# Query rotation behind tile 7's division, narrower diagonal scores, and a last token tile in four pieces

**Profile.** The page is one execution under the profiler, slowest core; times in us unless marked ns, Lnnn a source line. Parts: engine busy times, 40 slices in busy tenths (PEclk is TensorE's granted clock), DMA queues, the critical chain, the costliest instruction groups (busy, mean ns, idle before and its releaser), DMA issues.

```text
span 2427.7 us, 37729 instructions; the slowest of 8 cores (2409.1 to 2427.7 us)
## 1 busy us (share of the span) xinstructions
PE 2350.1 (97%) x14720; PEld 1225.6 (50%) x14720; DVE 915.2 (38%) x1608; ACT 575.8 (24%) x749; POOL 92.0 (4%) x192
## 2 busy tenths in 40 slices
PE   4999999999999999999999899999999999999998
PEld 2444444444444444678777744444444444444443
DVE  7334465645555570555555366111110111001134
ACT  3000221212121101577677633110011101000002
POOL 1000000000000000100000000010000000000000
PEclk9999999999999999999999999999999999999999
DMA  9983422223232134944241643484434444344445
GB/s 234 177 110 80 135 87 92 85 75 98 66 96 83 44 83 115 227 121 126 90 123 71 158 136 108 80 146 72 85 70 79 78 70 87 74 88 75 78 87 208
DMA packets 95228, 254.57 MB, mean 105 GB/s; under 512 B 9040, under 2 KB 58320, under 8 KB 82640
## 3 DMA queue, kind: packets, MB, share of 16 engines
q0 software_dynamic: 24768, 102.77, 24.6%
q1 hardware_dynamic: 70288, 149.39, 19.9%
HBM read 300.23 MB, written 54.66 MB: 146 GB/s over the span
## 4 chain that ended last, share of the span: by engine, by line
PE 86%; DVE 5%; DMA 4%; SPq 2%; issue 2%; ACT 1%; DVEq 0%; ACTq 0%
PE psA L452 8%; PE psB L452 7%; PE psD L464 7%; PE psC L464 7%; PE psE L479 4%; PE psE L597 3%; PE psD L603 3%; PE psE L603 3%; PE psA L603 3%; PE psA L597 3%; PE psB L597 3%; PE psC L597 3%; PE psB L603 3%; PE psA L612 3%; PE psE L612 3%; PE psB L612 3%
## 5 line engine op out<-in xcount | busy, mean ns | idle before, releaser
L452 PE MATMUL psA<-lnT,wk_sb 128*128 128x512 bf16 x1024 | 235.3, 386 | 9.4 <-ACT lnT L656 5.9
L464 PE MATMUL psC<-wv_sb,lnT 128*128 128x512 bf16 x1024 | 233.1, 381 | 4.3 <-ACT vout L664 4.3
L464 PE MATMUL psD<-wv_sb,lnT 128*128 128x512 bf16 x1024 | 233.1, 381 | 3.0 <-ACT vout L664 3.0
L452 PE MATMUL psB<-lnT,wk_sb 128*128 128x512 bf16 x1024 | 229.5, 379 | 0.0
L452 PEld LDWEIGHTS psA<-lnT,wk_sb 128*128 128x128 bf16 x1024 | 101.2, 99 | 134.3 <-issue 17.9
L672 ACT ACTIVATE esb<-psB 128x1024 bf16<-128x1024 f32 x144 | 147.2, 1022 | 63.9 <-PE psB L493 63.7
L464 PEld LDWEIGHTS psC<-wv_sb,lnT 128*128 128x128 bf16 x1024 | 100.0, 98 | 123.6 <-issue 7.2
L464 PEld LDWEIGHTS psD<-wv_sb,lnT 128*128 128x128 bf16 x1024 | 100.2, 98 | 122.9 <-issue 5.8
L452 PEld LDWEIGHTS psB<-lnT,wk_sb 128*128 128x128 bf16 x1024 | 100.1, 98 | 120.3
L672 ACT ACTIVATE esb<-psA 128x1024 bf16<-128x1024 f32 x144 | 147.2, 1022 | 44.0 <-PE psA L493 43.6
L479 PE MATMUL psE<-lnq,wq_sb 128*128 128x512 bf16 x480 | 129.7, 381 | 1.1 <-ACT vout L664 1.1
(11 more groups left out here) (160 smaller groups left out, 2898.1 us busy)
## 6 DMA issues: line engine op xcount, KB each, us to landing
xt<-xk SPq DMA_DIRECT2D x24, 1024.0 KB, 6.0
gsb<-wg POOLq DMA_DIRECT2D x44, 512.0 KB, 7.0
usb<-wu POOLq DMA_DIRECT2D x44, 512.0 KB, 9.1
dsb<-wd POOLq DMA_DIRECT2D x44, 512.0 KB, 5.8
vsb<-v_scr SPq DMA_DIRECT2D x8, 2064.0 KB, 16.6
k_scr<-kout SPq DMA_DIRECT2D x128, 128.0 KB, 2.1
ksb<-k_scr SPq DMA_DIRECT2D x16, 1024.0 KB, 6.2
v_scr<-vout SPq DMA_DIRECT2D x117, 129.0 KB, 3.0
```

The source lines that it names most:

```text
L452: mm = pe.matmul(bank[ku % 4], wk_sb[:, i, dc, :], lnT[s % 2][:, dc, :], start=dc == 0, stop=dc == DC - 1)
L464: mm = pe.matmul(bank[4 + vu % 2], lnT[s % 2][:, dc, 128 * j:128 * (j + 1)], wv_sb[:, q, dc, :], start=dc == 0, stop=dc == DC - 1)
```

**Starting point.**

| what | us |
|---|---|
| median of 3 runs (lowest, highest) | 2427.92 (2420.33, 2430.08) |
| the profiled execution: its own time | 2429.27 |
| its span on the slowest core (all cores) | 2427.7 (2409.1 to 2427.7) |
| TensorE busy | 2350.1 (97%) |
| VectorE busy | 915.2 (38%) |
| ScalarE busy | 575.8 (24%) |
| attention, 983 to 1383: TensorE busy | 381.13 of 400.00 |
| attention, 983 to 1383: ScalarE busy | 288.87 of 400.00 |

**Reference program.**

```python
def attention(x):                     # 16 heads of 128, d_model 2048
    q, k, v = rope(heads(x @ Wq.T)), rope(heads(x @ Wk.T)), heads(x @ Wv.T)
    s = where(causal, q @ k.T / sqrt(128), -inf)
    return merge(softmax(s) @ v) @ Wo.T
def ffn(x):                           # 5632 inner columns
    hdn = silu((x @ gate_w.T) * gate_s) * ((x @ up_w.T) * up_s)
    return (hdn @ down_w.T) * down_s
x = x + layernorm(attention(layernorm(x)))      # x: 2 x 4096 x 2048
out = x + layernorm(ffn(layernorm(x)))
```

**Patch.** The second rotation of a head's queries is issued in group 14, behind the division of the tile with index 6 (the seventh), in place of group 13. A score product of a diagonal pair takes only the query columns from `32 * (kt - 4 * t)` on, but for the first two groups of the program. The last token tile's norm, sum and store are issued in four pieces of 512 columns.

```diff
--- before.py
+++ after.py
@@ -361,13 +361,19 @@
                 sp.dma_start(out=x2s[0][:], in_=x2_scr[0]).then_inc(x2s_ld[0], 16)
                 sp.dma_start(out=x2s[1][:], in_=x2_scr[1]).then_inc(x2s_ld[1], 16)
                 for t in range(8):
+                    if t == 7:
+                        for c in range(4):
+                            cols = slice(512 * c, 512 * (c + 1))
+                            sp.wait_ge(fin, 8 + c)
+                            sp.dma_start(out=out_h[t, :, cols], in_=x2s[1][:, cols]).then_inc(out_st[1], 16)
+                        continue
                     sp.wait_ge(fin, t + 1)
                     sp.dma_start(out=out_h[t], in_=x2s[t % 2][:]).then_inc(out_st[t % 2], 16)
                     if t + 2 < 8:
                         sp.wait_ge(out_st[t % 2], 16 * (t // 2 + 1))
                         sp.dma_start(out=x2s[t % 2][:], in_=x2_scr[t + 2]).then_inc(x2s_ld[t % 2], 16)
                 sp.wait_ge(out_st[0], 16 * 4)
-                sp.wait_ge(out_st[1], 16 * 4)
+                sp.wait_ge(out_st[1], 16 * 7)
 
             @block.gpsimd
             def _(pool):
@@ -490,9 +496,11 @@
                         pe.wait_ge(exp_done, b - 1)
                     for i in range(8):
                         t, kt = PAIRS[8 * g + i]
-                        mm = pe.matmul((psA, psB)[b % 2][:, 128 * i:128 * (i + 1)],
+
+                        lo = max(0, 32 * (kt - 4 * t)) if b >= 2 else 0
+                        mm = pe.matmul((psA, psB)[b % 2][:, 128 * i + lo:128 * (i + 1)],
                                        ksb[h % 2][:, 128 * kt:128 * (kt + 1)],
-                                       qT[h % 3][:, 128 * t:128 * (t + 1)], start=True, stop=True)
+                                       qT[h % 3][:, 128 * t + lo:128 * (t + 1)], start=True, stop=True)
                     mm.then_inc(sc_mm, 1)
 
                 def values(b):
@@ -701,8 +709,11 @@
                     act.wait_ge(d_scale, t + 1)
                     if t >= 1:
                         act.wait_ge(fin, t)
-                    act.activation(yd[:], vd[:, t, :], AF.Identity, scale=rs[0][:, 0:1], bias=rs[0][:, 1:2]
-                                   ).then_inc(d_norm, 1)
+
+                    for c in range(4 if t == 7 else 1):
+                        cols = slice(512 * c, 512 * (c + 1)) if t == 7 else slice(0, D)
+                        act.activation(yd[:, cols], vd[:, t, cols], AF.Identity, scale=rs[0][:, 0:1],
+                                       bias=rs[0][:, 1:2]).then_inc(d_norm, 1)
 
             @block.vector
             def _(dve):
@@ -795,8 +806,9 @@
                         copy_half(h - 1, 1)
                     if g == 8:
                         copy_half(h, 0)
-                    if h + 2 < H and g in (7, 13):
-                        rotate_queries(2 * (h + 2) + (g == 13))
+                    if h + 2 < H and g in (7, 14):
+
+                        rotate_queries(2 * (h + 2) + (g == 14))
                 finish(H - 1, 7)
                 copy_half(H - 1, 1)
 
@@ -859,8 +871,11 @@
                     dve.bn_aggr(mv[0][:], bst[t][:]).then_inc(d_var, 1)
                     scale_rows(0, d_root, t + 1, d_scale)
                     dve.wait_ge(x2s_ld[t % 2], 16 * (t // 2 + 1))
-                    dve.wait_ge(d_norm, t + 1)
-                    dve.tensor_tensor(x2s[t % 2][:], x2s[t % 2][:], yd[:], ALU.add).then_inc(fin, 1)
+                    for c in range(4 if t == 7 else 1):
+                        cols = slice(512 * c, 512 * (c + 1)) if t == 7 else slice(0, D)
+                        dve.wait_ge(d_norm, t + 1 + c)
+                        dve.tensor_tensor(x2s[t % 2][:, cols], x2s[t % 2][:, cols], yd[:, cols], ALU.add
+                                          ).then_inc(fin, 1)
 
     return nc
```

**After the run.** About level: a run takes 0.25% less time than it did.

| | before | after |
|---|---|---|
| median of 13 runs each, taken on the same chips, us | 2423.55 | 2418.66 |
| median of the runs that the ratio counts (11 and 9), us | 2423.0 | 2417.38 |
| ratio, 95% interval | | 0.9975, 0.9966 to 0.9985 |
| the profiled execution: its own time, us | 2429.27 | 2417.31 |
| its span on the slowest core (all cores), us | 2427.7 (2409.1 to 2427.7) | 2415.8 (2400.9 to 2415.8) |

The ratio leaves out runs in which one die was held at a lower clock. It stands for 6.0 us of 2423.55 (3.6 to 8.2): a little faster, within half a per cent. The two profiled spans differ by 11.9 us, more than that: each is a single execution, and chance delays lie in it (before, the eight cores alone lie 18.6 us apart); the two last lines of the table are the steadier reading.

The account below looks back on a forecast made before the run. The prediction saw TensorE waiting at each head's end and the tail lying on the path. Rotation, narrow scores and tail, 3 + 3 + 3 = 9 us, gave 2419 us, range 2408 to 2428.

Parts of the forecast that it names:

- The rotation: At each head's end, dividing before the second rotation removes TensorE's transpose wait; about 3 us of 9.7 us comes back.
- 0.2 us per head back: At a head's end, the wait moves to tile 7's mask, so only this much of the transpose wait is regained.
- The narrow scores: Diagonal score products lose 192 of 512 columns per tile; 10 us if time followed columns, counted as 3 us.
- The tail: Last token tile's norm, sum and store in pieces overlap, the sum ending near 2422.4; about 3 us, certainly on the path.
- The other side: Rotation holds tile 7's mask 0.6 us longer in 14 heads, narrow products save nothing: 2433 us; chance of slower 0.06.

**Why the time fell by 6 us, and where the prediction held.**

**The outcome.** The time was forecast at 2419 us (2408 to 2428), most likely within half a per cent; it came to 2418.66 us, a ratio of 0.9975 (0.9966 to 0.9985), or 6.0 us. The forecast had summed three equal terms, 3 + 3 + 3 = 9 us, below a three-run median of 2427.92; with more runs the kernel before stands at 2423.55. So part of the closeness is luck: a base some 4 us too high made up for a gain 3 us too large. Of the three terms one was wrong, one too small and one too large.

**The main cause: by the traces, the narrower diagonal scores give two thirds of the gain, the tail in pieces one third, and the moved rotation nothing.** A head with a rotation fell from 24.96 to 24.67 us, 0.29 us in each of 14 heads, 4.1 us; the tail fell by 2.1 us; together 6.2 us, against 6.0 by the runs. With the narrow scores alone the time fell by 0.22% (0.10 to 0.33) and a head to 24.61 us. With the tail in pieces alone the time fell by 0.17% (0.07 to 0.27), and the heads did not change. These intervals are too wide to settle the shares by themselves. With the rotation's move alone the ratio was 0.9992 (0.9980 to 1.0004) and a head took 24.95 us.

**The rotation (forecast 3 us, measured 0).** The mechanism was forecast rightly: dividing tile 6 first frees TensorE's transpose, but the rotation stays ahead of tile 7's mask in VectorE's queue, so the wait moves to the mask. The runs show it: 9.7 us of waiting before the transpose became 10.1 us of waiting for the mask with the move alone, and 11.6 us in the whole change. The step that failed is the size, "0.2 us per head back". It was read from a single head's end, the ninth, and that head was not typical:

```profile
1211.69 0.17 DVE L762 RECIPROCAL rc<-psC 128x1 f32<-128x1 f32 x1 [0.52 <-PE psD L510]
...
1212.53 0.22 PE L520 MATMUL psE<-ident_s,ctxk 128*128 128x128 bf16 x1 [1.02 <-DVE ctxk L765]
```

Its VectorE stood 0.52 us before the division, where other heads showed 0.17 us (why is not shown; it is so on every core); so the mask and the products behind it were 0.35 us late there already, and the wait before the transpose was about 1.0 us, the longest of the 14, against 0.69 us on average. In a typical head the last four products of tile 7 started 4.98 us behind the start of group 13's value products before, and 4.97 us behind it with the move alone. The total and the number of waits, 9.7 us in 14, would have told that the head was an outlier.

That the rotation ahead of the mask causes this wait was shown by shortening it: with its three products on a quarter of the columns, the mask started as soon as its exponential was done, the wait fell from 11.6 to 0.2 us, a head took 23.78 us, and the time was 12.9 us below the whole change. The other reading, that ScalarE's exponentials set the pace there and no shorter wait could help, is ruled out by that run; they become the limit at this place only once the wait is gone, and then take back 0.11 us a head. The trace shows VectorE taking its work in order, the mask 0.17 us behind the rotation's last step. The Trainium skill, page TensorE: Matmul & The Clock Gate, section Architectural detail: the array is 16× 32×32, not 1× 128×128, says that ScalarE and VectorE work strictly first in, first out; this trace agrees.

**The narrow scores (forecast 3 us, measured by the heads 4.9 alone and 4.1 in the whole change).** The doubt was whether a product with fewer columns costs less when its weight tile is loaded whole, and how many of the tiles lie on TensorE's path. Each tile that lay there gave 0.07 us, nearly the 0.08 us that its columns would make. Alone, five of eight tiles paid; of the others, two stood where ScalarE's exponentials set the pace, as the forecast feared of several, and one only lengthened the wait before the transpose. In the whole change four paid, because the one just ahead of the mask only lengthened the wait for it. So by the heads the move cost the narrow scores 0.06 us each, 0.8 us in 14; no run had the narrow scores and the tail without the move. The Trainium skill, page TensorE: Matmul & The Clock Gate, section Wait — 56ns, not 53.3ns?, gives columns over 2.4 GHz plus 2.5 ns a product, and never under about 25 ns. An estimate from that page of the Trainium skill for products of 128, 96, 64 and 32 columns against four of 128 is 0.071 us a tile; the 0.07 us measured here agrees, with a weight load for every product.

**The tail (forecast 3 us, measured 2.1).** It lay on the path, as forecast. Two terms were mis-sized. Four pieces of the norm took 2.93 us against 2.09 in one, so the sum could start only 0.91 us after the norm's start, not 0.6, and each piece of the sum took 0.70 us, not 0.65: the sum ended 0.77 us earlier, where 1.2 were forecast. From the end of the sum to the end of the span it was 2.8 us, against 2.5 forecast and 4.1 before.

**The other side.** The forecast's way to be slower, a mask held 0.6 us longer per head than the old wait with narrow products that save nothing, did not occur: with the move alone the wait for the mask was 0.72 us where the one before the transpose had been 0.69 us on average, and the narrow products did save.

**What to carry to other kernels.**

When one engine works through a queue in order and another waits for two things in it, reordering the two moves the wait unless the engine has time to spare between them: follow each waiter to the same later product before and after, and compare those two times. Size a repeated wait by its mean over all occurrences, never by one head of the timeline, and look at that head's neighbours for an odd gap. Cutting work into pieces overlaps it but pays a start per piece: here 0.28 us for each added piece of the norm and 0.17 us of the sum.

**What the runs showed of the hardware that was not expected.**

At attention's start TensorE waits 2.1 us for the first exponentials. On some cores its clock then halves for a few microseconds. The busy time by stretches of core 7, after (stretch, its length, busy time and count of TensorE, its weight loads, VectorE, ScalarE and GpSimd; granted clock, DMA share, GB/s):

```profile
968.00:970.00 2.00, 0.37 (x8) 0.40 (x9) 1.64 (x4) 1.99 (x3) 2.00 (x5) 1.00 1.03 305
970.00:972.00 2.00, 2.00 (x21) 1.60 (x19) 0.86 (x3) 1.31 (x2) 2.00 (x5) 0.65 0.97 328
972.00:974.00 2.00, 2.00 (x12) 1.16 (x11) 0.71 (x3) 1.02 (x1) 1.85 (x4) 0.50 0.90 237
974.00:976.00 2.00, 2.00 (x34) 1.76 (x32) 0.69 (x3) 1.02 (x1) 0.00 (x0) 1.00 1.00 201
```

The same place before, core 7:

```profile
976.00:978.00 2.00, 0.50 (x9) 0.53 (x10) 1.64 (x4) 1.99 (x3) 2.00 (x5) 1.00 0.93 301
978.00:980.00 2.00, 2.00 (x24) 1.41 (x22) 1.18 (x5) 1.48 (x3) 2.00 (x5) 1.00 1.02 199
```

After, TensorE was nearly idle from 968 to 970 and the clock then stood at 1.2 GHz (0.50) from 972 to 974; before, on the same core, the same idle stretch was followed by the full 2.4 GHz. It costs the first head about 1.65 us (25.26 us on cores without it, 26.9 with it, in the kernel before). It struck four of eight cores before and seven after, but also six with the move alone, so nothing shows that the change causes it. On three of the cores after, the first head took still longer (27.8 to 28.0 us): on core 0 the granted clock stood at 0.81 from 998 to 1008. Both are delays that differ from core to core within one execution.
